# Graph attention over a sparse adjacency: the steps of the tiles' logits set by another rule, the epilogue at a later transfer, other unit sizes

## What was changed

`tile_steps` now follows a small model of the gathers: a gather starts when the one before it is done, when its unit's index is there (`INDEX_LAG` steps after the unit's last step), and when the tile four ahead of it has been weighed (`SUMS_LAG` steps after its logits). The first 24 tiles get a step each. The units are four of 8, six of 4 and four of 2 tiles, in place of five, four and four. ScalarE's `normalise` and `store` move one piece later within their step.

The steps of logits that the two rules give, for some tiles:

| tiles | before | after |
|---|---|---|
| 0 to 7 | 10 11 12 13 13 14 15 16 | 11 12 13 14 15 16 17 18 |
| 8 to 15 | 18 19 20 21 21 22 23 24 | 19 20 21 22 23 24 25 26 |
| 24 to 31 | 34 35 36 36 37 38 39 40 | 35 35 36 37 38 39 40 41 |
| 32 to 39 | 42 43 44 44 45 46 47 48 | 41 42 43 44 45 46 47 47 |
| 52 to 57 | 58 59 60 60 61 62 | 59 59 60 61 62 63 |
| 58 to 63 | 63 64 64 65 66 67 | 64 65 65 66 67 68 |

```diff
-UNIT_TILES = (8,) * 5 + (4,) * 4 + (2,) * 4
+UNIT_TILES = (8,) * 4 + (4,) * 6 + (2,) * 4
 CHUNKS = 4
 STEPS = TILES
 ADJ_RING = 5
...
 RING = 4
 HEAD = BLOCKS // 2
 GATHER_STEPS = 0.8
+INDEX_LAG = 2.6
+ROWS_LAG = -0.2
+SUMS_LAG = 2.05
+EVEN = 24
 JB = 8
...
 def tile_steps(units):
 
-    steps, free = [], 0.0
+
+    steps, summed, free = [], [], 0.0
     for u in units:
-        ready = u.final + 2.6
         for _ in range(u.n):
-            free = max(free, ready) + GATHER_STEPS
-            steps.append(int(free + 0.2))
+            t = len(steps)
+            start = max(free, u.final + INDEX_LAG, summed[t - RING] if t >= RING else 0.0)
+            free = start + GATHER_STEPS
+            step = math.ceil(free + ROWS_LAG)
+            if t >= 2:
+                step = max(step, steps[t - 2] + 1)
+            if t >= 1:
+                step = max(step, steps[t - 1] + (t < EVEN))
             if u.final == STEPS - 1:
-                steps[-1] = max(STEPS, steps[-1])
-    for t in range(2, len(steps)):
-        steps[t] = max(steps[t], steps[t - 2] + 1)
+                step = max(step, STEPS)
+            steps.append(step)
+            summed.append(step + SUMS_LAG)
     return steps
...
-                    if c == 1:
+                    if c == 2:
                         for t in tiles(k - 2):
                             normalise(t)
-                    if c == 2:
+                    if c == 3:
                         for t in tiles(k - 3):
                             store(t)
```

More of the change, by code:

```diff
@@ L1 @@
+import math
 import numpy as np
```

## The computation

```
h  = relu(layernorm(x)) @ W1 + b1
e  = leaky_relu((h @ a1)[:, None] + (h @ a2)[None, :] + b2, 0.2)
p  = softmax(where(adj > 0, e, -1e12), axis=1)
out = x + elu(p @ h)
```

## Baseline

| | |
|---|---|
| time, median of three | 991.5 us (990.17 to 994.36) |
| profiled execution | 993.66 us, span 991.9 us |
| TensorE | 683.3 us busy (69%) |
| VectorE | 516.6 us busy (52%) |
| ScalarE | 597.8 us busy (60%) |
| GpSimd | 554.1 us busy (56%) |
| read and written | 344.85 MB and 16.81 MB |
| transfer engines, tenths in 40 slices | 7999988999999999999999999999999999999321 |

### Its profile

One profiled execution on the slowest core, in us unless ns is written; L12 is line 12 of the kernel. 1 busy time (PEld: TensorE's weight loads), 2 busy tenths in 40 slices (PEclk: granted clock), 3 DMA queues, 4 the chain that ended last, 5 costly groups with the idle time before them and its releaser, 6 DMA issues.

```text
span 991.9 us, 9897 instructions
## 1 busy us (share of the span) xinstructions
PE 683.3 (69%) x2615; PEld 406.6 (41%) x2654; DVE 516.6 (52%) x1928; ACT 597.8 (60%) x498; POOL 554.1 (56%) x557
## 2 busy tenths in 40 slices
PE   0577777657568676677686877777886876677654
PEld 0454555224334353344442544334453533445343
DVE  6666563812383336513463238374644648677762
ACT  0565566657568666766766667666576666667311
POOL 4111111177727772677447761777777674777762
PEclk9999999879788799777988787879888987988777
DMA  7999988999999999999999999999999999999321
GB/s 228 358 352 347 347 299 288 350 385 392 363 371 372 391 392 382 374 388 373 357 366 393 382 360 355 384 389 365 368 363 373 363 365 345 374 366 357 109 61 47
DMA packets 115336, 337.09 MB, mean 340 GB/s; under 512 B 20084, under 2 KB 37351, under 8 KB 115280
## 3 DMA queue, kind: packets, MB, share of 16 engines
q1 hardware_dynamic: 78928, 277.50, 75.6%
q0 software_dynamic: 27136, 50.57, 15.7%
q10 hardware_dynamic: 9216, 8.39, 2.5%
HBM read 344.85 MB, written 16.81 MB: 365 GB/s over the span
## 4 chain that ended last, share of the span: by engine, by line
DMA 36%; DVE 20%; PE 19%; ACT 12%; issue 7%; POOL 5%; ACTq 0%; POOLq 0%; DVEq 0%
DMA adj_sb<-adj 35%; ACT signs L468 10%; PE ps L623 7%; PE ps L554 6%; DVE slots L765 6%; POOL gathered L451 4%; PE ps L583 4%; DVE winners L750 3%; DVE winners L767 3%; DVE merged L767 3%; PE ps L543 2%; ACT gathered L476 1%; DVE exp_out L832 1%; DMA gathered<-table,index 1%; POOL gathered L427 1%
## 5 line engine op out<-in xcount | busy, mean ns | idle before, releaser
L451 POOL DMA_INDIRECT gathered<-table,index x512 | 518.2, 1012 | 267.4 <-issue 152.3
L468 ACT ACTIVATE signs<-adj_sb,below 128x2048 bf16<-128x2048 int32 x256 | 505.4, 1998 | 174.1 <-DMA adj_sb<-adj 166.0
L583 PE MATMUL ps<-signs,scaled 128*128 128x512 bf16 (+2 forms) x996 | 282.2, 424 | 203.1 <-ACT signs L468 200.5
L623 PE MATMUL ps<-gathered,weights 128*128 128x258 f32 x1024 | 286.0, 442 | 16.1 <-DVE weights L815 13.0
L623 PEld LDWEIGHTS ps<-gathered,weights 128*128 128x128 f32 x1024 | 229.4, 227 | 83.3 <-DVE weights L815 28.9
L583 PEld LDWEIGHTS ps<-signs,scaled 128*128 128x128 bf16 (+2 forms) x1024 | 94.1, 107 | 361.6 <-ACT signs L468 261.9
L750 DVE MAX8 winners<-ps 128x8 f32<-128x128 f32 x512 | 107.6, 283 | 186.2 <-PE ps L583 186.2
L796 DVE TENSOR_TENSOR logits<-s_spread,gathered 128x64 f32<-128x64 f32 x64 | 14.4, 225 | 170.3 <-DMA gathered<-table,index 169.8
L439 POOL DMA_DIRECT2D table<-gathered x32 | 23.5, 735 | 133.8 <-DVE s_cols L698 133.8
L554 PE MATMUL ps<-w_ext,gathered 128*128 128x258 f32 x256 | 62.2, 385 | 10.9 <-ACT gathered L476 9.8
L500 ACT ACTIVATE relu_out<-ps,recip 128x256 f32<-128x256 f32 x64 | 29.9, 467 | 57.6 <-DVE recip L825 57.6
(11 more groups left out here) (90 smaller groups left out, 374.4 us busy)
## 6 DMA issues: line engine op xcount, KB each, us to landing
adj_sb<-adj SPq DMA_DIRECT2D x256, 1024.0 KB, 14.2
table<-gathered POOLq DMA_DIRECT2D x32, 257.0 KB, 7.1
x_sb<-x SPq DMA_DIRECT2D x16, 512.0 KB, 11.4
gathered<-table,index POOLq DMA_INDIRECT x512, 5.7
out<-result ACTq DMA_DIRECT2D x64, 128.0 KB, 6.6
w_ext<-L_gnn_W SPq DMA_DIRECT2D x1, 256.0 KB, 2.7
gathered<-L_gnn_a SPq DMA_DIRECT2D x2, 128.0 KB, 4.2
w_ext<-L_gnn_b SPq DMA_DIRECT2D x1, 128.0 KB, 3.0
```

The source lines that it names most:

```text
L451: pool.indirect_dma_start(out=gathered[:, t % RING, q, 0:ROW], out_offset=None, in_=table, in_offset=bass.IndirectOffsetOnAxis(ap=index[:, ...
L468: nc.scalar.activation(signs[:, n % SIGN_RING, :, :], adj_sb[:, n % ADJ_RING, :, :], ACT.Sign, bias=below[:, :]).then_inc(signs_done, 1)
L583: last = nc.tensor.matmul(sums[k % 2][rows, cols], scaled[:, at, 0:u.groups], signs[:, n % SIGN_RING, t, cols], start=False, stop=(at == u ...
L623: last = nc.tensor.matmul(out_ps[q], weights[:, q, i, :], gathered[:, t % RING, i, :], start=(i == 0), stop=(i == PAIRS - 1))
```

## Timing with the edit

Change in run time: +0.56%.

| | median us | lowest to highest |
|---|---|---|
| before | 993.84 | 990.17 to 996.60 (6 runs) |
| changed | 999.72 | 997.96 to 1002.1 (6 runs) |

The changed kernel is slower: 1.0056 of the time before, with an interval of 1.0038 to 1.0073, 5.9 us by the medians. In the profiled executions the span goes from 991.9 to 998.6 us.

The account below looks back on a forecast made before the run. Transfer engines were taken to bound the kernel from about 200 to 910 us. A 9 us gain ahead of the last list less 5 us in the tail gave net 4 us less: 987 us, range 974 to 997.

Parts of the forecast that it names:

- 9 us gained ahead of the last list: Ahead of the last list: 3 us from 270 us, about 3 us over other stretches, 3 us from a single weighing.
- 5 us given back in the tail: Last gathers: tile 62's buffer comes free after tile 58's later weighing, 5.67 us plus a microsecond of logits; 5 us stays.
- Six of the 9 us: Stream from about 200 us: fewer waits lift slower stretches, 3 us in the row from 270 us, about 3 us elsewhere.
- The weak stretch: Row from 270 us, 36 us long: 362 GB/s against 393 undisturbed, from paired tiles and late gathers; 3 us to gain.
- the 68.9 us of waits for logits: ScalarE's total wait for logits with late gathers; each wait holds back signs and so the next transfers; most should go.
- The 3 us from the single weighing between two lists: Near the end, weighing two tiles (8.71 us) between two lists becomes weighing one (5.67 us): 3 us less.
- The prediction's slower rival: Whole kernel: full 7 us tail, no stream gain, some 3 us for list and units: 1001 us; slower by over 0.5%, 0.16.

## Afterwards

### Why the prediction missed

The forecast was 987 us, 4 us less than before: 9 us gained ahead of the last list, 5 us given back in the tail. Measured were 999.72 us, 5.9 more than before. That the last gather would have to wait for a weighing behind the last list was named rightly, though the second such wait, one gather earlier, was missed. The terms of the sum were mis-sized, all to the same side: the tail cost 7 to 8 us, and ahead of the last list 0.4 us was gained in the profiled pair.

**The main cause of the loss is a buffer that comes free later.** The gathered rows have four buffers, so tile 62 reuses the buffer of tile 58, and tile 60 that of tile 56. The new rule puts the logits of 56, 57 and 58 one step later. For tile 58 that step comes after the last list, so its weighing ran from 952.57 to 959.14 us, and GpSimd, which had the index of tile 62 from about 950.3 us, began that gather at 960.00 us instead of 951.51. The last two tiles then need their 16 gathers of 1.3 us one after another, and nothing is left that could hide the delay. With the steps of tiles 56 to 58 put back and all else as changed, the kernel took 990.13 us, 9.6 us less; the kernel before with the new steps of the last eight tiles alone took 1002.32 us, 8.5 us more; the changed kernel with five buffers, its steps untouched, took 993.12 us, 6.6 us less. The steps undone, the steps alone and the wait taken away all point to the same cause. These differences hold more than the tail; the spans from the last list's closing instruction to the end give the tail itself, 42.7 us before, 49.8 changed, 41.7 with the steps put back, 50.4 with the new steps alone and 42.3 with five buffers.

**The tail's price was put at 5 us and is 7.1 to 8.1.** The forecast saw the weighing and a microsecond of logits ahead of the gather, some 7 us, and then let only 5 of it stay, for which no row gave a reason. Behind the last list there is only the chain from index to gathers to weighing to store, so nearly all of it stays: the last rows landed 8.3 us later, the last weighing ended 7.1 us later. The wait is also longer than 7 us: between the index and the weighing lie logits, the exponents on ScalarE, and the finishing and inverting of other tiles, which VectorE has ahead of the weights, and the weighing took 6.58 us rather than 5.67. And there are two such stands: GpSimd lost 5.49 us ahead of tile 60's gather as well, because the weighing of tile 56 had gone one step on, so tile 61's gathers ended at 954.95 us, already 4.6 us behind the index of tile 62.

**The gain ahead of the tail was put at 9 us and is some 3, nearly all of it lost again.** With the steps of tiles 56 to 58 put back, the kernel took 0.9962 of the time before (0.9942 to 0.9982), 3.7 us less; and the changed kernel is 2.6 us faster than the kernel before with the new steps of the last eight tiles. In the changed kernel itself the last list closed at 948.81 us, against 949.23 before. Six of the 9 us were to come from lifting stretches in which the transfers ran at a lower rate, and the step that failed there is the reading of weak stretches as time to be won. The waits went, as forecast: ScalarE's for logits and reciprocals together fell from 126.5 to 76.6 us. But its wait for adjacency rose from 166.0 to 216.3 us, 50 for 50. The weak stretch was misread as well: it was put down to two tiles in a step and to gathers that came late. The wait for a late gather, 8.54 us, lay ahead of that stretch, and of the step with two tiles only a wait of the epilogue, 3.50 us at 270.69 us, fell into it; the wait for logits within it, 4.94 us, was for VectorE, which had just closed a unit's list (at 292.98 us). The timeline of ScalarE before the change:

```profile
254.68 0.35 ACT L492 ACTIVATE exps<-logits,zero_col 128x64 f32<-128x64 f32 x1 [8.54 <-DVE logits L800]
...
293.66 0.35 ACT L492 ACTIVATE exps<-logits,zero_col 128x64 f32<-128x64 f32 x1 [4.94 <-DVE logits L800]
```

And not each of the 68.9 us of waits for logits held back signs: 21.8 of them came after the last signs were taken, at 932.5 us. The stretch from 270 to 306 us rose from 362 to 377 GB/s, and the one from 306 to 370 us fell from 393 to 377. By 400 us both kernels had moved as many bytes, 140.6 and 140.7 MB, and the last piece of adjacency landed at 926.90 us before and 927.86 after. A stretch at a lower rate behind a late gather is no loss of its own where the transfers left over are moved faster later: the mean rate to the end counts.

That the transfers set this pace is supported by one run of a kernel that leaves out a quarter of the gathers: the last piece of adjacency then landed 46 us sooner, while ScalarE's wait for logits was no shorter (58.6 against 52.8 us). The issues of these gathers on GpSimd went with them, so GpSimd isn't fully ruled out; but with a fifth buffer, which cut its wait for weighings from 78.6 to 24.6 us, the last piece landed no sooner (928.45 us). The Trainium skill, "Perfetto Trace Analysis", section "Identifying the Most-Contended Engine", advises judging transfers by the use of HBM rather than by the occupancy of their 16 engines, since occupancy misleads. This case agrees: the share was 1.03 at 393 GB/s (306 to 370 us, before the change) and still 1.01 at 359 GB/s (700 to 800 us, after it), so a share near 1 doesn't tell at which rate the engines work.

**The 3 us from the single weighing between two lists were taken up by work that the same steps moved.** The weighing did shrink, from 8.71 to 6.23 us, and VectorE came out behind it 1.5 us ahead (909.71 against 911.18 us). But the logits of tile 56 went one step on, and with them the three instructions that make the scores and bounds for tiles 56 to 63, 2.3 us in all. Before, they began at 898.51 us, and VectorE then waited 6.26 us, so that they cost nothing; now they stood straight ahead of a list, which began at 912.04 instead of 911.18 us. The traces of the kernel before with the new last steps and of the changed kernel with five buffers show them in the same place (from 911.91 and 911.93 us), and with the steps of tiles 56 to 58 put back they began at 893.48 us and the last list closed 2.8 us sooner than in the changed kernel. No run moved these three instructions alone, so their price is read from the chain and not measured by itself.

The prediction's slower rival gave 1001 us, close to the 999.72 measured, from a tail of 7 us, no gain in the stream and 3 us for the added list and the smaller units. Its tail is the one measured, 7.1 us; the 3 us are not what the traces show, so the closeness of the sum is in part luck.

What stays open is how the 2.6 to 3.7 us that the rest of the change is worth divide between the even early steps, the later epilogue and the units. The traces show where they come and go: the three kernels with the new early steps, epilogue and units were 4 to 7 us ahead at the end of step 15 and within 2 us of the two with the old ones at step 20; 3 to 7 us behind at step 45, where the units of 4 bring 8 to 14 gathers forward (306 to 311 against 297 and 298 issued by 670 us), and between 6 us ahead and 2 us behind at step 59. The parts were not tried one by one.

### What to carry to other kernels

Where a ring of buffers feeds the tail, write down for each of the last transfers which earlier piece of work frees its buffer, and in which step that work stands on every engine; a model of the schedule has to give a higher price to a slip across the last long instruction than to one within the stream. Ask, too, what other work hangs on the same step number: here 2.3 us of VectorE moved with it to a place where it counted. Ahead of the tail, ask whether the resource that sets the pace would have made up for the weak stretch anyway, and compare the bytes moved by some later time rather than the rate of the stretch. A delay at the very end counts in full, and a wait removed in a stream that is already full counts for little.

### What the runs showed of the hardware

The gathers, rows of 1028 bytes, cost the transfer engines more than the bytes of their packets say: 10.44 MB of them took 39 us of all 16 engines, 0.27 MB a us, by the difference of two kernels' queues, while the adjacency's queue moved 277.50 MB in 75.2% of 998.6 us, 0.37 MB a us. (The profile page's account of HBM reads fell by 344.85 - 328.01 = 16.84 MB, which is all 128 x 128 spots of these gathers at 1028 bytes; by that count the rate would be 0.43 MB a us.) The Trainium skill, "DMA: Bandwidth & Descriptors", section "Where 436 GB/s comes from", puts the limit of HBM for one core near 358 GB/s when it feeds SBUF, as half of what a stack gives; here the one core that the kernel uses moved 393 GB/s over 64 us (306 to 370 us, before the change), so over that stretch the measurement lies above that figure; over the whole span its packets came to 340 GB/s.

One gather held GpSimd for 1.0 us, and the next mostly began 1.3 us after the start of it: from the start of the first to the start of the last, the 16 gathers of the last two tiles took 981.12 - 960.00 = 21.1 us in the changed kernel and 972.74 - 951.51 = 21.2 us before, with 2.9 us between the first two in both. That piece of the tail didn't move with the order of the work around it.
